# Expert pairs: the turn of the gated rows directly behind the tokens' turn, ahead of the up products

### What is the reference?

```python
x = x + jnp.tanh(g_xattn[0]) * attention(layernorm(x), ctx_2048, ...)
...
combine = zeros((n, E)).at[arange(n)[:, None], top_i].set(top_p)   # top 2 of 8
h1 = jnp.einsum('nc,efc->enf', xf, expert_fc1)     # E = 8, f = 176, c = 256
h2 = jnp.einsum('nc,efc->enf', xf, expert_fc2)
h = jax.nn.silu(h1) * h2
out_e = jnp.einsum('enf,ecf->enc', h, expert_proj)
y = jnp.einsum('ne,enc->nc', combine, out_e)
y = y + sigmoid(xf @ shared_gate_w.T) * shared
```

### What was edited?

In a step of TensorE, the turn of the gated rows of pair m-2 moves, with its waits, from behind the up products of pair m-1 to ahead of them. The orders of the other engines stay as they are.

```diff
@@ -1684,6 +1684,16 @@
                     ins_.then_inc(xb_turned, 1)
                 if isinstance(m, int) and m < 2:
                     down(BEFORE - 1, SH_CHUNKS - 2 + m)
+                if there(m, 2):
+                    if isinstance(m, int) and m == 2:
+                        pe.wait_ge(sh_taken, BEFORE * GT)
+                    pe.wait_ge(b_hidden, m * 2 - 2)
+                    wait_for(pe, b_low, m - 2)
+                    for b in range(2):
+                        for i in range(2):
+                            at_ = b * 2 * P + i * P
+                            ins_ = pe.transpose(ps[:, 4, at_:at_ + P], hb_tok[:, q % 2, b, i * P:(i + 1) * P], ident[:, :])
+                    ins_.then_inc(b_turned, 1)
                 if there(m, 1):
                     r = (q + 1) % 2
                     pe.wait_ge(xb_low, m)
@@ -1695,16 +1705,6 @@
                             ins_ = three_products(pe, ps[:, 2 + b, 0:F2], xbt_h[:, r, b, part], xbt_l[:, r, b, part],
                                                   e12_h[:, kc, cols], e12_l[:, kc, cols], kc == 0, kc == KC - 1)
                         ins_.then_inc(up_done, 1)
-                if there(m, 2):
-                    if isinstance(m, int) and m == 2:
-                        pe.wait_ge(sh_taken, BEFORE * GT)
-                    pe.wait_ge(b_hidden, m * 2 - 2)
-                    wait_for(pe, b_low, m - 2)
-                    for b in range(2):
-                        for i in range(2):
-                            at_ = b * 2 * P + i * P
-                            ins_ = pe.transpose(ps[:, 4, at_:at_ + P], hb_tok[:, q % 2, b, i * P:(i + 1) * P], ident[:, :])
-                    ins_.then_inc(b_turned, 1)
                 if isinstance(m, int) and m == PAIRS + 2:
                     pe.wait_ge(xb_low, PAIRS)
                     up(BEFORE, 0, (0,))
```

### What does the profiler show before the change?

One profiled execution on the slowest core, in us unless ns is written; L12 is line 12 of the kernel. 1 busy time (PEld: TensorE's weight loads), 2 busy tenths in 40 slices (PEclk: granted clock), 3 DMA queues, 4 the chain that ended last, 5 costly groups with the idle time before them and its releaser, 6 DMA issues. The chain is left out here.

```text
span 1136.2 us, 27442 instructions
## 1 busy us (share of the span) xinstructions
PE 1082.6 (95%) x8498; PEld 958.0 (84%) x8499; DVE 828.5 (73%) x1718; ACT 680.6 (60%) x2324; POOL 683.7 (60%) x881
## 2 busy tenths in 40 slices
PE   5799999999999999999999999858999899999997
PEld 3698888889888888888888888747877899998886
DVE  5888888887888888788878878637545666564667
ACT  5666776777677677767767776613344455554322
POOL 3577777777678778777777786621777000002775
PEclk9899999999999999999999999868999999999999
DMA  8111121121112112111211111136677344445664
GB/s 292 42 45 49 56 70 47 43 76 47 47 47 76 43 47 65 59 47 43 81 43 47 61 53 39 34 113 193 209 256 246 118 135 133 129 129 177 210 208 148
DMA packets 103137, 113.72 MB, mean 100 GB/s; under 512 B 10154, under 2 KB 90419, under 8 KB 102707
## 3 DMA queue, kind: packets, MB, share of 16 engines
q1 hardware_dynamic: 89650, 87.89, 24.7%
q0 software_dynamic: 6144, 16.79, 4.5%
q10 hardware_dynamic: 7296, 8.46, 2.5%
HBM read 62.76 MB, written 50.33 MB: 100 GB/s over the span
## 5 line engine op out<-in xcount | busy, mean ns | idle before, releaser
L399 ACT ACTIVATE sq_junk<-qk 128x128 bf16<-128x128 f32 x640 | 189.0, 299 | 57.8 <-DVE qk L541 57.7
L1205 POOL DMA_INDIRECT ex_all<-sorted_y,slot x64 | 67.1, 1048 | 177.1 <-DMA sorted_y<-raw_p 157.9
L343 POOL TENSOR_TENSOR rnorm<-meansq,neg_half 128x4 f32<-128x4 f32 x160 | 161.7, 1011 | 12.6
L62 PE MATMUL yb<-wo_h,ot_h 128*128 128x256 f32 x512 | 155.3, 303 | 0.0
L64 PE MATMUL yb<-wo_h,ot_l 128*128 128x256 f32 x512 | 144.7, 283 | 0.0
L63 PE MATMUL yb<-wo_l,ot_h 128*128 128x256 f32 x512 | 144.6, 282 | 0.0
L348 POOL TENSOR_TENSOR qk<-qk,rnorm 128x512 f32<-128x512 f32 x128 | 133.2, 1040 | 10.0
L528 DVE TENSOR_TENSOR qt_l<-turn,qt_h 128x512 f16<-128x512 f32 x128 | 85.6, 689 | 63.3 <-ACT qt_h L489 63.0
L399 ACT ACTIVATION_READ_ACCUMULATOR sq_junk<-qk 128x1 f32 x640 | 121.2, 189 | 0.0
L325 POOL TENSOR_TENSOR probs<-probs,row_max 128x512 f32<-128x512 f32 x64 | 68.9, 1076 | 84.9 <-DVE row_max L565 84.9
L541 DVE TENSOR_TENSOR qk<-work,bias 128x512 f32<-128x512 f32 x160 | 105.9, 678 | 18.2 <-PE work L64 18.2
(11 more groups left out here) (217 smaller groups left out, 3412.4 us busy)
## 6 DMA issues: line engine op xcount, KB each, us to landing
sorted_x<-zeros SPq DMA_DIRECT2D x32, 288.0 KB, 2.7
raw_p<-sorted_x SPq DMA_DIRECT2D x36, 256.0 KB, 2.7
sorted_y<-raw_p SPq DMA_DIRECT2D x36, 256.0 KB, 2.2
xt<-in_x_dram SPq DMA_DIRECT2D x32, 128.0 KB, 2.2
ct<-in_ctx_dram SPq DMA_DIRECT2D x32, 128.0 KB, 2.2
xr<-in_x_dram SPq DMA_DIRECT2D x32, 128.0 KB, 2.0
x_scratch<-x SPq DMA_DIRECT2D x32, 128.0 KB, 1.7
x_scratch<-xn SPq DMA_DIRECT2D x32, 128.0 KB, 1.8
```

The lines of the kernel that those rows point to most:

```text
L62: eng.matmul(out, stat_hi, mov_hi, start=first, stop=False)
L343: pool.tensor_tensor(rnorm[:, s], meansq[:, s], neg_half[:, s], ALU.pow).then_inc(rn_ready, 1)
L399: ins_ = act.activation(sq_junk[:, col:col + HD], qk[:, col:col + HD], ACT.Square, scale=1.0 / QK_GAIN, accum_out=sumsq[:, 4 * j + h:4 * j ...
L1205: pool.indirect_dma_start(picked[:, t, s, :], None, sorted_y, bass.IndirectOffsetOnAxis(ap=slot[:, s, t:t + 1], axis=0)).then_inc(y_in[t / ...
```

### How long did it take before?

| what | value |
|---|---|
| time, median of 3 runs (lowest to highest) | 1138.78 us (1136.02 to 1140.16) |
| time of the profiled execution, its span | 1137.97 us, 1136.2 us |
| mean granted TensorE clock | 0.978 |
| busy TensorE matmul, weight load | 1082.6 us (95%), 958.0 us (84%) |
| busy VectorE, ScalarE, GpSimd | 828.5 us, 680.6 us, 683.7 us |

### Faster or slower?

New time over old: 1.0173, so slower.

| what | before | changed |
|---|---|---|
| time, median of 4 runs (lowest to highest) | 1139.45 us (1136.02 to 1140.16) | 1158.53 us (1156.72 to 1159.30) |
| time of the profiled execution, its span | 1137.97 us, 1136.2 us | 1159.3 us, 1157.5 us |
| mean granted TensorE clock | 0.978 | 0.973 |

The ratio is 1.0173, 95% interval 1.0160 to 1.0185: the changed kernel is slower by 19.1 us.

A forecast was written before the change was run, and what follows sets the result against it. The prediction took TensorE to bound the pair stage at 3.96 us a pair. The move adds a wait of 0.56 us in about 35 pairs, 19.6 us on top of 1138.8 us, giving 1158.4 us, range 1151 to 1164.

The forecast's parts named there:

- TensorE sets the pace of the pairs at 3.96 us: Pair stage: TensorE issues without a gap, one pair taking 3.96 us from one tokens' turn to the next.
- The work stays the same, and the gated turn now comes ahead of the low parts: TensorE, pair stage: no instruction added or removed; the gated turn is reached at 969.22, the low parts end near 969.70.
- The strongest objection: Gated turn: low parts come half a microsecond sooner, no wait, time stays at 1138.8 us; chance within 0.5%: 0.09.
- 0.56 us a pair over 35 pairs: TensorE at the gated turn: stands about 0.48 us plus 0.08 us in about 35 of 36 pairs, 19.6 us.
- the 0.08: Gated turn: some 0.08 us for the release, added to the 0.48 us that TensorE stands in each pair.
- The last groups follow, so the loss lands whole on the end: After the pair stage: the last four groups follow TensorE's end of it, so all 19.6 us reach the kernel's end.

### Why was the prediction right in its cause, and which terms were off?

**The main cause** of the 19.1 us is the wait of the gated turn for the low parts of the pair before, which must be taken out of the single PSUM bank first. It made a pair take 4.455 us instead of 3.96. It is shown from two sides. With two banks taking turns, and the new order kept, the kernel took 1139.55 us; with the one bank kept, but the high and low parts of the gated rows moved ahead of the SiLU and the gating on ScalarE and VectorE, it took 1138.49 us. The kernel before, on the same chip, took 1137.63 us. The changed kernel took 1158.53 us against 1139.45 us.

**TensorE sets the pace of the pairs at 3.96 us.** Right. In 55 us in the middle of the stage TensorE was busy for 55.00 us before and 51.41 us after, at the same full clock, and did 419 matmuls before and 374 after.

**The work stays the same, and the gated turn now comes ahead of the low parts.** Right. After the change TensorE had 30 waits on the second of the two subtractions that make the low parts, where it had one. With that subtraction of 0.43 us left out, an ordinary pair took 4.00 us, and the time fell to 1144.15 us, 14.4 us below the changed kernel (12.6 us, when each is set beside its own runs of the kernel before).

**The strongest objection, that low parts come half a microsecond sooner so that no wait appears.** It did not happen, but part of it did. The prediction let the chain from the second SiLU's start to the last subtraction's end shrink from 2.01 us to about 1.87; it shrank to 1.71 (976.78 to 978.49 in the changed trace). The high part started 0.22 us behind the SiLU's start, while the SiLU's row of 0.32 us was not over.

**0.56 us a pair over 35 pairs.** The step that was mis-sized. From the gated turn of pair 1 to that of pair 33 (counted from 0) the 32 intervals took 4.455 us each (902.88 us to 1045.45 us), 0.49 us more than 3.96: a shorter chain, but 0.15 us from its end to the turn instead of 0.08. No row had been given for the 0.08, and the trace before had 0.15 as well, at its one such wait (1032.24 + 0.43 = 1032.67, turn at 1032.82). Over the 32 intervals the loss is 15.8 us. The rest lies at the stage's end, which the sum took for an ordinary stretch. Before, the last gated turns were closer together, as the steps there lack a tokens' turn and, in the last, the up products too:

```profile
1027.02 0.60 PE L1706 MATMUL ps<-ident,hb_tok 128*128 128x128 f32 x4
...
1030.54 0.60 PE L1706 MATMUL ps<-ident,hb_tok 128*128 128x128 f32 x4
...
1032.24 0.43 DVE L1545 TENSOR_TENSOR hid_h<-ps,hid_h 64x256 fp32r<-64x256 f32 x1
...
1032.82 0.63 PE L1706 MATMUL ps<-ident,hb_tok 128*128 128x128 f32 x4 [0.53 <-DVE hid_h L1545]
```

In the changed kernel the same three turns (the last three rows; the first is that of pair 1) stay at the chain's pace:

```profile
902.88 0.63 PE L1695 MATMUL ps<-ident,hb_tok 128*128 128x128 f32 x4 [1.45 <-DVE hid_h L1545]
...
1045.45 0.63 PE L1695 MATMUL ps<-ident,hb_tok 128*128 128x128 f32 x4 [0.32 <-DVE hid_h L1545]
...
1049.89 0.63 PE L1695 MATMUL ps<-ident,hb_tok 128*128 128x128 f32 x4 [0.76 <-DVE hid_h L1545]
...
1054.33 0.63 PE L1695 MATMUL ps<-ident,hb_tok 128*128 128x128 f32 x4 [0.76 <-DVE hid_h L1545]
```

5.80 us became 8.88, 3.1 us more. The loop kept its 4.44 us a pair, though TensorE had less to do in these steps and stood for 0.76 us instead of 0.32. From the tokens' turn of pair 2 to the last gated turn the stage took 138.27 us before and 157.05 after, 18.8 us more. That the forecast of 1158.4 us lies so near to 1158.53 is in part luck: a loss taken 0.07 us a pair too large made 2.1 us too much over the 32 intervals, the last two intervals got 1.1 us of their 3.1, and the two errors nearly cancel.

**The last groups follow, so the loss lands whole on the end.** Right. From the last gated turn to the end of the span it was 103.4 us before and 103.2 after. (The profiled spans differ by 21.3 us, more than the medians; 2.7 us of that had already gone before the tokens' turn of pair 2, where the changed execution had a lower granted clock, 0.66 from 889 to 894 us against 1.00. What the clock alone cost there is not shown.)

The Trainium skill bears on this in "Perfetto Trace Analysis", section "Optimizing Tensor Performance", Matmuls: independent groups of matmuls should rotate through different PSUM banks, so that ScalarE and VectorE empty one while the next is filled. The traces agree: with two banks the gated turn started at 967.41 us while the second subtraction still ran in the other bank until 967.70. The same page, section "Identifying Performance Opportunities", says that a gap that repeats on the engine that should be saturated can mean too little SBUF or PSUM for the next tile. Here the gap recurred in 30 turns, and a second bank closed it; so did a new order of the two other engines, with no bank added.

### What carries over to other kernels?

When an instruction moves forward in the engine that sets the pace, ask for each of its waits when it will be met, in the order of the engines that meet it: here the turn moved ahead of the up products, but the emptying of its bank stayed behind the SiLU of those same products, which closed a loop of 4.45 us around 3.96 us of work. Move the consumers along (1138.49 us), or give the tile a second bank (1139.55 us; the kernel before beside them 1137.63 us); the move alone costs 1.7%, and even with its cost taken away it brings no gain, as TensorE had no wait to lose. And reckon such a loop to the end of its stage, since it keeps its length where the pacing engine's steps become shorter.

### What did the runs show of the hardware that was not expected?

Once in six pairs, at the head of TensorE's loop, where the experts' numbers are read, the changed kernel stood still ahead of the tokens' turn. Three turns in its TensorE timeline, the last behind such a head:

```profile
937.41 0.60 PE L1682 MATMUL ps<-ident,raw_p 128*128 128x128 f32 x4
938.32 0.63 PE L1695 MATMUL ps<-ident,hb_tok 128*128 128x128 f32 x4 [0.31 <-DVE hid_h L1545]
942.61 0.65 PE L1682 MATMUL ps<-ident,raw_p 128*128 128x128 f32 x4 [0.57 <-issue]
```

The kernel before had no such gap in its TensorE waits; nor had the kernel with two banks, in which the five steps with a head took 3.97 to 4.13 us from gated turn to gated turn, and the steps between them 3.93 to 3.99. In the changed kernel the gap came in place of the wait for the low parts and cost nothing more: six pairs with a head in them took 26.75 us (947.41 to 974.16), 4.46 each. With the second subtraction left out it did cost, 4.60 us instead of 4.00 in one pair of six. So the gap stood in the two kernels whose pace the loop through the other engines set, and not in those where TensorE ran on; why is not shown, as no run tested it alone.
